# Local stack of a transformer kernel: normed rows transposed behind k, attention's transposes ahead of the wide products, the second value product between scores and output projection

## The chip, the cores and the metric

The kernel runs on one core of a Trainium2 chip. The metric is the device time of one execution in microseconds (us). The engines are TensorE (PE, its weight loads PEld), VectorE (DVE), ScalarE (ACT), GpSimd (POOL) and SyncE (SP), which here only issues transfers. Each engine goes through its own instructions strictly in the order in which they are written, and waits on semaphores for the others.

## What is computed

Four sublayers follow each other on x of shape (4, 1024, 128): full attention, the "local stack", a low-rank attention and a rotary attention with a mixture of experts. The change is in the local stack alone, which is, six layers deep:

```python
for i in range(DEPTH):   # 6
    x = attn_layer(shift_tokens(x), Wqkv[i], q_scale[i], k_scale[i], Wo[i]) + x
    x = ffn_layer(shift_tokens(x), ln_g[i], ln_b[i], W1[i], b1[i], W2[i], b2[i]) + x

def attn_layer(x, Wqkv, qs, ksc, Wo):      # 16 heads of 64
    q, k, v = split(x @ Wqkv)              # 128 -> 3 * 1024
    q = l2norm(q) * qs; k = l2norm(k) * ksc
    q = q*cos*scale + rotate_half(q)*sin*scale
    k = k*cos*inv   + rotate_half(k)*sin*inv
    return local_attention(q, k, v) @ Wo   # windows of 32, each with the one before

def ffn_layer(x, g, bln, W1, b1, W2, b2):
    xn = layernorm(x) * g + bln
    a, gate = split(xn @ W1 + b1)
    return a * gelu(gate) @ W2 + b2
```

## The kernel before

**Tiles and steps.** A layer has four batch rows of 1024 tokens; a batch row has eight tiles of 128 tokens. So there are 6 x 4 = 24 batches of eight steps, 192 steps in all. `Tile_(n, s)` is tile s (0 to 7) of batch n. Each engine has a function `step(now)`, which is called once per step and writes out that engine's instructions: unrolled for the first batch, in a hardware loop over the batches for the rest. The work is pipelined over three steps: `now.a` is the tile whose projections are made in this step, `now.b1` the tile one step back (its q and k are transposed, its scores and exponentials made), `now.b2` the tile two steps back (its weights are transposed, multiplied with v, normalized, projected by Wo and added to the residual).

**The feed-forward part** works on groups of four tiles, spread over four steps by `now.stage = (s - 2) % 4` and at least six steps behind. Stage 0: TensorE transposes x1 (L1709), VectorE takes the moments at the end of its step and asks GpSimd for the root. Stage 1: VectorE's `center` makes xn (L1994), TensorE transposes xn (L1714), ScalarE makes xnT out of it with gain and shift (L1846), TensorE makes three "wide" products (feed_up, L1730, the gates), ScalarE their Gelus (L1822), between a load of the Gelu table (L1859) and one of the Exp table (L1866). Stage 2: three more wide products, each multiplied with its gate by VectorE's `hidden` (L2002). Stage 3: three products with w2 (L1720), then VectorE's `settle_tile` (L2009, L2011). Stage 1 is met at s = 3 and s = 7, stage 3 at s = 1 and s = 5.

**One step, by engine.** TensorE: project 0 and 1 (q), turn_weights (L1638), project 2, turn_qk of q (L1663), mix (weights times v, L1650, with a tiny product of L1645 ahead), project 3, turn_qk of k (L1663), project 4 (first half of v), turn_att (L1673), scores (mask L1684, then L1689), attend_out (output projection, L1700), project 5 (second half of v). Every project is two matmul passes of L1629 of 128x512; a wide product two of L1730. ScalarE: evict (L1790) takes q and k out of PSUM as raw, square (L1795) squares it, copy_weights (L1800), copy_qk (L1806), copy_att (L1811), value (L1817) takes v, fetch (L1782) the next tile's input, and two blocks of eight exponentials (L1830). VectorE: sum of pr and its reciprocal (L1903, L1908), `cosine` 0 and 1 (L1915), normalize (att, L1922), cosine 2, squares (L1930), add_turned 0 (L1960), cosine 3, squares, maxima of the scores (L1966), eight small operations for the inverse root (L1940 to L1954), residual (L1975, L1978), add_turned 1 (L1960). GpSimd: rotate (L1588) twice for q and twice for k, the tail of kT (L1607), scale of q and of k (L1596), in stage 0 the root (L1613) between these two.

**What couples the engines.** pS, one PSUM tile, holds scores and mixed values in turn, pF one that the feed-forward part shares, and pT[0], pT[1] all transposes. Six projections and the wide products take turns in two banks, pA[0] and pA[1]; the order in which they do so is the table FULL (project 0 to 4, then the three wide ones where there are any, then project 5), and wait_bank makes a product wait until the one two places ahead in it has been read.

## Time and profile before

| | us |
|---|---|
| three runs | 7322.0, 7331.09, 7331.83 |
| median | 7331.09 |
| the profiled execution | 7332.8 |
| its span | 7331.1 |

| whole span | busy us | share |
|---|---|---|
| PE | 6201.0 | 85% |
| DVE | 5455.3 | 74% |
| ACT | 4049.9 | 55% |
| POOL | 2425.2 | 33% |

A share is busy time over the span. The local stack lies from about 858 to 4800 us. In a timeline a row gives the start, the length, the engine, the source line, what is written and read, how many instructions are merged, and in square brackets how long the engine sat idle before the first of them and what it had then waited for ("issue": nothing that the profile shows).

### The profile page before, as it was taken

How to read it: one execution, taken by the hardware profiler on the slowest of the kernel's cores; microseconds unless marked ns; L12 is line 12 of the kernel's file. 1: busy time of each engine (PE TensorE's matmuls, PEld its weight loads, DVE VectorE, ACT ScalarE, POOL GpSimd, SP SyncE). 2: the span in 40 equal slices, each digit the busy share in tenths (PEclk: the TensorE clock that was granted, in tenths of full speed). 3: DMA queues.
4: the chain of work that ended last, by engine and by line, in shares of the span. 5: the costliest groups of instructions: out<-in, count | busy, mean ns of one | idle time of the engine just before them, and what ended most of it. 6: DMA issues, size and time to landing. Idle time of an engine off the chain costs nothing. (4 is left out here: it accounts for less than half of the span.)

```text
span 7331.1 us, 213811 instructions
## 1 busy us (share of the span) xinstructions
PE 6201.0 (85%) x80192; PEld 3648.3 (50%) x80192; DVE 5455.3 (74%) x9914; ACT 4049.9 (55%) x8862; POOL 2425.2 (33%) x1545
## 2 busy tenths in 40 slices
PE   6888688888888888888888888868999768888898
PEld 3333355555555555555555555533444433334555
DVE  6655699898998899889889989876555565564444
ACT  3444476667666766676667666654434334443222
POOL 1000355555555555555555555510000000000000
PEclk8888799999999999999999999989999878888999
DMA  2010122222222222222222222223222120001000
GB/s 67 28 30 27 40 54 54 55 69 55 55 66 58 55 57 69 52 55 63 60 54 55 66 58 55 54 92 104 65 69 52 48 54 27 26 26 33 1 0 12
DMA packets 326499, 370.06 MB, mean 50 GB/s; under 512 B 80208, under 2 KB 219600, under 8 KB 325584
## 3 DMA queue, kind: packets, MB, share of 16 engines
q1 hardware_dynamic: 325584, 357.87, 19.1%
q8 instruction: 573, 9.39, 0.6%
q14 instruction: 342, 2.80, 0.1%
HBM read 115.64 MB, written 39.85 MB: 21 GB/s over the span
## 5 line engine op out<-in xcount | busy, mean ns | idle before, releaser
L1588 POOL TENSOR_TENSOR rot_local<-raw_local,tab_local 128x512 f32<-128x512 f32 x768 | 1282.3, 1691 | 380.1 <-ACT raw_local L1790 366.2
L1629 PE MATMUL pA_local<-wqkv_local,xsT_local 128*128 128x512 f32 x2304 | 1190.3, 619 | 107.4 <-ACT vt_local L1817 58.6
L1596 POOL TENSOR_TENSOR qk_local<-qk_local,inv_local 128x1024 f32<-128x1024 f32 x384 | 733.3, 1910 | 1082.6 <-DVE inv_local L1954 899.9
L1915 DVE TENSOR_TENSOR qk_local<-raw_local,tab_local 128x512 f32<-128x512 f32 x768 | 1022.6, 1351 | 2.6 <-ACT raw_local L1790 2.6
L1830 ACT ACTIVATE pr_local<-pS_local,mx_local 128x64 f32<-128x64 f32 x3072 | 676.6, 350 | 388.8 <-DVE mx_local L1966 388.8
L1960 DVE TENSOR_TENSOR qk_local<-qk_local,rot_local 128x1024 f32<-128x1024 f32 x384 | 661.8, 1724 | 6.0
L1790 ACT ACTIVATE raw_local<-pA_local 128x512 f32<-128x512 f32 x768 | 454.7, 641 | 351.2 <-PE pA_local L1629 343.8
L832 DVE TENSOR_REDUCE peaks_low_rank<-ring_low_rank 128x1 f32<-128x512 f32 (+3 forms) x608 | 399.7, 663 | 333.1 <-PE ring_low_rank L717 218.3
L920 ACT ACTIVATE prob_low_rank<-s_low_rank 128x1024 f32<-128x1024 f32 (+3 forms) x384 | 310.9, 811 | 493.6 <-PE s_low_rank L770 266.7
L832 DVE TENSOR_REDUCE peaks_rope<-ring_rope 128x1 f32<-128x512 f32 (+3 forms) x608 | 376.5, 659 | 257.9 <-PE ring_rope L717 213.1
L832 DVE TENSOR_REDUCE peaks_mha<-ring_mha 128x1 f32<-128x512 f32 (+3 forms) x608 | 376.5, 659 | 254.8 <-PE ring_mha L717 212.3
L1629 PEld LDWEIGHTS pA_local<-wqkv_local,xsT_local 128*128 128x128 f32 x2304 | 365.7, 193 | 371.0 <-issue 178.9
L920 ACT ACTIVATE prob_rope<-s_rope 128x1024 f32<-128x1024 f32 (+3 forms) x384 | 306.6, 812 | 386.3 <-PE s_rope L766 208.5
L920 ACT ACTIVATE prob_mha<-s_mha 128x1024 f32<-128x1024 f32 (+3 forms) x384 | 306.7, 812 | 383.6 <-PE s_mha L766 205.3
L1795 ACT ACTIVATE sq_local<-raw_local 128x512 f32<-128x512 f32 x768 | 489.6, 638 | 0.0
L1663 PEld LDWEIGHTS pT_local<-ident,qk_local 128*128 128x128 f32 x3072 | 393.1, 152 | 169.9 <-issue 151.8
L1930 DVE TENSOR_REDUCE ssq_local<-sq_local 128x16 f32<-128x1024 f32 x384 | 464.2, 1209 | 0.0
L1663 PE MATMUL pT_local<-ident,qk_local 128*128 128x128 f32 x3072 | 442.6, 291 | 7.3 <-POOL qk_local L1596 6.1
L1700 PEld LDWEIGHTS pO_local<-aoT_local,wo_local 128*128 128x128 f32 x3072 | 371.0, 192 | 73.2 <-issue 68.1
L766 PE MATMUL s_low_rank<-q_low_rank,k_low_rank 96*128 96x512 bf16 (+7 forms) x1536 | 376.3, 334 | 30.9 <-DMA q_low_rank<-npkT_low_rank 30.7
L714 PE MATMUL ring_low_rank<-k_low_rank,q_low_rank 96*128 96x512 bf16 (+3 forms) x1536 | 367.7, 333 | 20.2 <-DMA k_low_rank<-scratch_low 20.2
L1700 PE MATMUL pO_local<-aoT_local,wo_local 128*128 128x128 f32 x3072 | 381.5, 277 | 0.3 <-issue 0.2
(404 smaller groups left out, 12397.4 us busy)
## 6 DMA issues: line engine op xcount, KB each, us to landing
v_local<-vt_local SPq DMA_DIRECT2D x3072, 64.0 KB
scratch_low<-split_low_rank SPq DMA_DIRECT2D x64, 384.0 KB, 2.6
k_low_rank<-scratch_low SPq DMA_DIRECT2D x128, 128.0 KB
q_low_rank<-scratch_low SPq DMA_DIRECT2D x32, 384.0 KB
k_mha<-scratch_mha SPq DMA_DIRECT2D x96, 96.0 KB
wqkv_local<-in_local_wqkv SPq DMA_DIRECT2D x36, 256.0 KB, 2.9
k_rope<-scratch_mha SPq DMA_DIRECT2D x96, 96.0 KB
q_low_rank<-scratch_low SPq DMA_DIRECT2D x32, 256.0 KB
```

The lines of the kernel that those rows point to most:

```text
L832: dve.reduce_max(peaks[:, part, h:h + len(segs), qt % CH], src[:, 0:len(segs) * wide].rearrange("p (a b) -> p a b", b=wide), AX.X).then_in ...
L920: act.activation(prob[s % 4][:, :, off:CW], s2[s % 2][:, :, off:CW], ACT.Exp).then_inc(exped.sem, 1)
L1588: ins_ = pool.tensor_tensor(ro[:, :, m * half:(m + 1) * half], rw[:, :, (1 - m) * half:(2 - m) * half], sine, ALU.mult)
L1596: pool.tensor_tensor(part, part, inv[:, m, :].unsqueeze(2).broadcast_to([P, H, DH]), ALU.mult).then_inc(scaled[m].sem, 1)
L1629: pe.matmul(bank_of(now, "p", j)[:], xsT[a.s % 4][:, 0:P], wqkv[:, j * CW:(j + 1) * CW], start=True, stop=True) \
L1663: ins_ = pe.transpose(pT[p // 4][:, p % 4, :], src[:, p, :], c.ident[:])
L1700: ins_ = pe.matmul(pO[:, 0:P], wo[:, p, :], aoT[:, p, :], start=p == 0, stop=p == HP - 1)
L1795: act.activation(sq[:, j, :], raw[:, j, :], ACT.Square).then_inc(sq_ready.sem, 1)
L1830: ins_ = act.activation(pr[:, p, h, :], pS[:, h, p, :], ACT.Exp, bias=mx[:, h * HP + p:h * HP + p + 1])
L1915: dve.tensor_tensor(qk[a.s % 2][:, j, :].rearrange("p (h d) -> p h d", d=DH), raw[:, j, :].rearrange("p (h d) -> p h d", d=DH), table, ALU ...
L1930: dve.reduce_sum(ssq[:, m, :], sq[:, 2 * m:2 * m + 2, :].rearrange("p a (h d) -> p (a h) d", d=DH), AX.X) \
L1960: dve.tensor_tensor(q, q, rot[:, 2 * m:2 * m + 2, :], ALU.add).then_inc(added[m].sem, 1)
```

## The change

Only the order inside `step` of TensorE and of ScalarE is changed; no instruction is added or dropped, and banks are given out as before.

- TensorE: the transposes of the feed-forward part (feed_first of stages 0 and 1) go from ahead of q's transposes to behind k's. Attention's transposes (turn_att) go ahead of the first two wide products (stages 1 and 2). Project 5 goes from the end of the step to behind the scores and the third wide product, ahead of the products with w2 (stage 3) and of the output projection.
- ScalarE: xnT goes behind the third square, copy_att ahead of the Gelu table and the Gelus, and the second value copy ahead of both blocks of exponentials.

```diff
@@ TensorE, step @@
                 if a:
                     project_(now, 2)
-                if now.g and now.stage < 2:
-                    feed_first(now)
                 if b1:
                     turn_qk(b1, 0)
...
                 if b1:
                     turn_qk(b1, 1)
+                if now.g and now.stage < 2:
+                    feed_first(now)
                 if a:
                     project_(now, 4)
                 wide = now.g and now.stage in (1, 2)
+                if b2:
+                    turn_att(now)
                 if wide:
                     feed_up(now, 0)
                     feed_up(now, 1)
-                if b2:
-                    turn_att(now)
                 if b1:
                     scores(b1)
                 if wide:
                     feed_up(now, 2)
+                if a:
+                    project_(now, 5)
                 if now.g and now.stage == 3:
                     feed_first(now)
                 if b2:
                     attend_out(b2)
-                if a:
-                    project_(now, 5)
@@ ScalarE, step @@
                     square(a, 0)
-                if g and now.stage == 1:
-                    need(act, nT_done, g, 1)
-                    need(act, ffn_in, Layer(g.layer), 16 * 6)
-                    act.activation(xnT[:], pF[:], ACT.Identity, scale=gain[:], bias=shift_[:]).then_inc(xnT_ready.sem, 1)
                 if b1:
                     copy_qk(b1, 0)
...
                     square(a, 2)
+                if g and now.stage == 1:
+                    need(act, nT_done, g, 1)
+                    need(act, ffn_in, Layer(g.layer), 16 * 6)
+                    act.activation(xnT[:], pF[:], ACT.Identity, scale=gain[:], bias=shift_[:]).then_inc(xnT_ready.sem, 1)
+                if a:
                     value(now, 0)
                     square(a, 3)
-                if g and now.stage == 1:
-                    act.preload_act_table(ACT.Gelu)
-                    gelu(now, 0)
-                    gelu(now, 1)
                 if b2:
                     copy_att(b2)
                 if g and now.stage == 1:
-                    gelu(now, 2)
+                    act.preload_act_table(ACT.Gelu)
+                    for f in range(NF):
+                        gelu(now, f)
                     act.preload_act_table(ACT.Exp)
...
-                if b1:
-                    exponentials(b1, 0)
                 if a:
                     value(now, 1)
                 if b1:
+                    exponentials(b1, 0)
                     exponentials(b1, 1)
```

TensorE in a step of stage 1 (the last of the first batch), from project 2 to the scores; before:

```order
959 L1629 MATMUL pA_local<-wqkv_local,xsT_local 128x512
960 L1714 MATMUL pF_local<-ident,xn_local 128x128 x4
961 L1663 MATMUL pT_local<-ident,qk_local 128x128 x8
962 L1645 MATMUL pS_local<-identb 128x2
963 L1650 MATMUL pS_local<-v_1_local,PT_local 32x64 x64
964 L1629 MATMUL pA_local<-wqkv_local,xsT_local 128x512
965 L1663 MATMUL pT_local<-ident,qk_local 128x128 x8
966 L1629 MATMUL pA_local<-wqkv_local,xsT_local 128x512
967 L1730 MATMUL pA_local<-xnT_local,w_local 128x512 x2
968 L1673 MATMUL pT_local<-ident,att_local 128x128 x8
```

The same stretch in the changed kernel:

```order
964 L1629 MATMUL pA_local<-wqkv_local,xsT_local 128x512
965 L1663 MATMUL pT_local<-ident,qk_local 128x128 x8
966 L1645 MATMUL pS_local<-identb 128x2
967 L1650 MATMUL pS_local<-v_1_local,PT_local 32x64 x64
968 L1629 MATMUL pA_local<-wqkv_local,xsT_local 128x512
969 L1663 MATMUL pT_local<-ident,qk_local 128x128 x8
970 L1714 MATMUL pF_local<-ident,xn_local 128x128 x4
971 L1629 MATMUL pA_local<-wqkv_local,xsT_local 128x512
972 L1673 MATMUL pT_local<-ident,att_local 128x128 x8
973 L1730 MATMUL pA_local<-xnT_local,w_local 128x512 x2
```

The four transposes of xn moved past the q transposes, the value product (L1650), project 3 and the k transposes, and attention's transposes past two wide products.

ScalarE in the same step, from the k copies to the fetch; before:

```order
332 L1806 ACTIVATE kT_local<-pT_local 128x4x128 x2
333 L1795 ACTIVATE sq_local<-raw_local 128x512
334 L1817 ACTIVATE vt_local<-pA_local 128x512
335 L1795 ACTIVATE sq_local<-raw_local 128x512
336 L1859 ACT_TABLE_LOAD
337 L1822 ACTIVATE gate_local<-pA_local,b_local 128x512 x2
338 L1811 ACTIVATE aoT_local<-pT_local 128x512 x2
339 L1822 ACTIVATE gate_local<-pA_local,b_local 128x512
340 L1866 ACT_TABLE_LOAD
341 L1782 ACTIVATE xsT_local<-stream 128x129
```

and changed:

```order
325 L1806 ACTIVATE kT_local<-pT_local 128x4x128 x2
326 L1795 ACTIVATE sq_local<-raw_local 128x512
327 L1855 ACTIVATE xnT_local<-pF_local,shift_local,gain_local 128x512
328 L1817 ACTIVATE vt_local<-pA_local 128x512
329 L1795 ACTIVATE sq_local<-raw_local 128x512
330 L1811 ACTIVATE aoT_local<-pT_local 128x512 x2
331 L1862 ACT_TABLE_LOAD
332 L1822 ACTIVATE gate_local<-pA_local,b_local 128x512 x3
333 L1865 ACT_TABLE_LOAD
334 L1782 ACTIVATE xsT_local<-stream 128x129
```

xnT comes here from ahead of the q copies, and the copies of attention's transposes stand ahead of the table and all three Gelus.

## Rows read from the trace of the kernel before

**Rows 1.** Stretch table, local stack: length, busy PE, PEld, DVE, ACT, POOL, clock.

```profile
858.00:4800.00 3942.00, 3397.25 (x62496) 2251.53 (x62496) 3527.16 (x5673) 2722.12 (x7008) 2287.25 (x1392) 0.97 0.23 58
```

**Rows 2.** List of waits: who waited for whom, us in total, times, longest.

```profile
PE pF_local L1714 <- DVE xn_local L1994: 200.0, 48, 4.6
```

**Rows 3.** VectorE's timeline, stage 1 at s = 7 and the start of the next step.

```profile
2615.32 2.65 DVE L1915 TENSOR_TENSOR qk_local<-raw_local,tab_local 128x512 f32<-128x512 f32 x2
2619.87 1.29 DVE L1922 TENSOR_TENSOR att_local<-pS_local,tot_local 128x512 f32<-128x512 f32 x2 [1.90 <-PE pS_local L1650]
2621.07 0.68 DVE L1915 TENSOR_TENSOR qk_local<-raw_local,tab_local 128x512 f32<-128x512 f32 x1
...
2623.95 1.75 DVE L1915 TENSOR_TENSOR qk_local<-raw_local,tab_local 128x512 f32<-128x512 f32 x1
...
2628.65 1.29 DVE L1966 TENSOR_REDUCE mx_local<-pS_local 128x8 f32<-128x512 f32 x2 [1.81 <-PE pS_local L1689]
...
2635.81 1.22 DVE L1903 TENSOR_REDUCE tot_local<-pr_local 128x16 f32<-128x1024 f32 x1 [0.91 <-ACT pr_local L1830]
```

**Rows 4.** TensorE's timeline in the same step.

```profile
2615.45 0.92 PE L1714 MATMUL pF_local<-ident,xn_local 128*128 128x128 f32 x4 [4.08 <-DVE xn_local L1994]
...
2618.01 1.81 PE L1650 MATMUL pS_local<-v_local,PT_local 64*32 64x64 f32 x128
...
2620.72 1.04 PE L1663 MATMUL pT_local<-ident,qk_local 128*128 128x128 f32 x8
...
2628.20 0.31 PE L1689 MATMUL pS_local<-kT_local,qT_local 64*32 64x64 f32 x5 [0.78 <-issue]
...
2629.40 1.95 PE L1700 MATMUL pO_local<-aoT_local,wo_local 128*128 128x128 f32 x16
...
2633.85 1.98 PE L1629 MATMUL pA_local<-wqkv_local,xsT_local 128*128 128x512 f32 x4 [1.64 <-issue]
```

**Rows 5.** GpSimd's timeline in the same step: scale of k.

```profile
2613.84 1.91 POOL L1596 TENSOR_TENSOR qk_local<-qk_local,inv_local 128x1024 f32<-128x1024 f32 x1
```

**Rows 6.** ScalarE's timeline at the end of the same step.

```profile
2630.31 1.28 ACT L1866 ACT_TABLE_LOAD   x1
...
2633.39 0.65 ACT L1817 ACTIVATE vt_local<-pA_local 128x512 f32<-128x512 f32 x1
2633.87 1.81 ACT L1830 ACTIVATE pr_local<-pS_local,mx_local 128x64 f32<-128x64 f32 x8
```

**Rows 7.** VectorE's and GpSimd's timelines at s = 5: cosines 2 and 3, rotations.

```profile
2741.12 1.78 DVE L1915 TENSOR_TENSOR qk_local<-raw_local,tab_local 128x512 f32<-128x512 f32 x1
...
2745.08 1.21 DVE L1915 TENSOR_TENSOR qk_local<-raw_local,tab_local 128x512 f32<-128x512 f32 x1
...
2737.61 6.43 POOL L1588 TENSOR_TENSOR rot_local<-raw_local,tab_local 128x512 f32<-128x512 f32 x4
```

**Rows 8.** VectorE's timeline, the batch's other stage 1 (s = 3): its waits.

```profile
2700.99 1.29 DVE L1922 TENSOR_TENSOR att_local<-pS_local,tot_local 128x512 f32<-128x512 f32 x2 [1.64 <-PE pS_local L1650]
...
2709.09 1.29 DVE L1966 TENSOR_REDUCE mx_local<-pS_local 128x8 f32<-128x512 f32 x2 [1.07 <-PE pS_local L1689]
...
2715.97 1.22 DVE L1903 TENSOR_REDUCE tot_local<-pr_local 128x16 f32<-128x1024 f32 x1 [0.86 <-ACT pr_local L1830]
```

**Rows 9.** Timelines of TensorE and VectorE in stages 3 and 0.

```profile
2666.32 0.46 PE L1689 MATMUL pS_local<-kT_local,qT_local 64*32 64x64 f32 x33 [1.10 <-issue]
2666.71 2.84 PE L1720 MATMUL pF_local<-gate_local,w_local 128*128 128x512 f32 x6
...
2676.32 0.60 PE L1709 MATMUL pF_local<-ident,x_local 128*128 128x128 f32 x4
...
2670.14 0.74 DVE L2009 SCALAR_TENSOR_TENSOR stream<-pF_local,b_local,x_local 64x512 f32 x1
...
2674.51 1.22 DVE L1903 TENSOR_REDUCE tot_local<-pr_local 128x16 f32<-128x1024 f32 x1 [0.97 <-ACT pr_local L1830]
...
2758.84 1.29 DVE L1922 TENSOR_TENSOR att_local<-pS_local,tot_local 128x512 f32<-128x512 f32 x2 [0.70 <-PE pS_local L1650]
```

## The prediction

> **What bounds the kernel now.** I read the stretch table first, for the local stack alone, since the change touches nothing else [rows 1]. It takes 3942 us for 24 batches of eight steps, 164 us a batch. VectorE is busy for 3527.16 us of it (89%), TensorE for 3397.25 (86%), ScalarE for 2722.12 and GpSimd for 2287.25. So VectorE is the nearest thing to a bound, and all it could ever give back is its idle time, 3942 - 3527 = 415 us. Next the list of waits [rows 2]: TensorE stands 200.0 us in 48 waits, 4.17 us each, ahead of the transposes of the normed rows, for VectorE's xn. That wait comes once in four steps, in stage 1. A TensorE wait costs something only if VectorE runs dry behind it, so the third view is VectorE's timeline in such a step [rows 3]. It runs dry three times: 1.90 us for the value product (pS), 1.81 for the scores, 0.91 for the exponentials. TensorE's timeline tells why [rows 4]: it sits 4.08 us with turn_qk, mix and the second value product queued behind a transpose that they don't need. The other stage-1 step of a batch shows the same with 1.64, 1.07 and 0.86 us [rows 8].
>
> **Stage 1 after the change, step that starts near 2606 us.** Nothing that VectorE does before xn is moved: the two cosine products end at 2615.32 + 2.65 = 2617.97. TensorE now goes from project 2 straight to turn_qk(0), mix and project 3, which need nothing of xn, some 4 us earlier; from the end of project 2 (2615.45 - 4.08 = 2611.37) the q transposes and mix take 0.9 and 1.8, so mix is done near 2614.2, long before 2617.97, and the 1.90 us wait goes. What is late next is the k transposition: its source is scaled by GpSimd at 2613.84 + 1.91 = 2615.75, call it X [rows 5]. xn is done by then, so its transposes, now behind k's, wait for nothing.
>
> The queue behind X on TensorE: from turn_qk(1) at 2620.72 to the end of the scores at 2628.20 + 0.31 = 2628.51 took 7.79 us, 0.78 of it a hole with the releaser "issue" [rows 4]. The xn transposes (0.92) are put into it, some 0.9, and attention's transposes meet att about 0.4 too soon (att is ready at 2617.97 + 1.29 = X + 3.5). With 0.1 of hand-over the scores end at X + 9.2 and the third wide product at X + 10.1 (0.89, from 2628.51 to the output projection at 2629.40). The Gelu table and Gelus 0 and 1 now stand behind the copy of attention's transposes, which comes near X + 4 and takes a microsecond; table 1.28 and two Gelus end near X + 7.7, ahead of X + 9.2, so that is hidden by the scores; without this cover the copy would cost its microsecond. (A Gelu of 128x512 I take like the value copy of that size, 0.65.) Then on ScalarE [rows 6]: Gelu 2 0.65, table 1.28, the fetch, a quarter of that size, 0.2, value 0.65 (its product is over at X + 11.0, so it doesn't wait), and two blocks of exponentials (1.81 a row, 3.5 together as they overlap): X + 16.4 = 2632.1.
>
> VectorE's own path: between the cosine products and the next sum of pr it idled 1.90 + 1.81 + 0.91 = 4.62 of 17.84 us (2617.97 to 2635.81), so its work is 13.2. One thing gets dearer. The third cosine product took 0.68 where GpSimd stood still [rows 3], but 1.78 where GpSimd's four rotations ran in one row of 6.43 us; the fourth then took 1.21 [rows 7] where this step's took 1.75 [rows 3]. With the earlier raw 3, GpSimd will rotate without a pause in stage 1 too: +1.10 - 0.55 = +0.55. VectorE is then ready at 2617.97 + 13.2 + 0.55 = 2631.7. The later of the two, 2632.1, counts: 2635.81 - 2632.1 = 3.7 us. TensorE's loop turns over here, with 1.64 us of issue [rows 4], and its first two products then end about 0.2 behind the exponentials, so 3.5 us.
>
> The Trainium skill bears on that dearer product ("SBUF — State Buffer", "Who interferes with whom"): a VectorE instruction with two SBUF inputs and a GpSimd instruction that reads SBUF can't run together, the second one waits until the first is through. The trace agrees with 0.68 against 1.78 us; had the two shared freely, the 0.55 would be nil and the forecast 24 x 0.55 = 13 us lower (only the other stage-1 step, below, is set by VectorE).
>
> **Stage 1, the other step.** The same without an issue hole and without the loop's turn: ScalarE's path is 0.78 shorter and doesn't decide; VectorE gets back 1.64 + 1.07 + 0.86 - 0.55 = 3.0 us [rows 8].
>
> **Stage 3 and 0.** In stage 3 the second product goes ahead of the three w2 products (2.84 in all) and the output projection. Scores end at 2666.32 + 0.46 = 2666.78; + 0.89 + 2.84 gives 2670.5, while settle_tile started at 2670.14, so VectorE loses 0.4, and residual another 0.2 behind the output projection (+1.8). Against it the exponentials no longer wait behind value(1) that waited for that product: the wait of 0.97 before the sum of pr goes [rows 9]. 0.97 - 0.6: net 0.3; in the batch's other stage-3 step VectorE has no wait ahead of the next sum of pr to give back; I put it at nil. In stage 0 the transposes of x1 (0.60) [rows 9] leave the way of mix: 0.1 in one step of the batch, 0.6 of a wait of 0.70 in the other. Sum 1.0 us a batch. The output projection's consumer in all stages: it now ends 0.89 + 1.95 = 2.8 us after the scores where no w2 products are between, and VectorE does the maxima and eight small operations for its inverse first, up to 3.36 us after the scores (2666.78 to 2670.14 [rows 9]), so residual doesn't wait, by a margin of 0.5. Stage 2 puts attention's transposes ahead of two wide products; their users (hidden) come later on VectorE: nothing. The product ahead of the output projection delays the first block of exponentials by its value copy and frees the second: equal within 0.3, and the sum of pr in those steps was not waiting. Nothing is added or taken away; GpSimd's and SP's queues keep their order, and the window transfers of v start a little sooner.
>
> **Sum.** 3.5 + 3.0 + 1.0 = 7.5 us a batch, 24 batches: 180 us. The profiled execution has 7332.8 us (span 7331.1), the median of the runs is 7331.09, so the offset is nil: 7331 - 180 = 7151, say 7150. Bounds for what isn't seen: issue holes. The rows show 0.78 and 1.10 us inside the score products of two steps of one batch; the first stands behind the long wait of stage 1, which may have shortened it. If a hole like the 1.10 of [rows 9] falls on the path in each of the 48 stage-1 steps with no slack, 53 us are lost; if the holes now on the path (0.78 and 1.10, once a batch each) drift under slack, 45 are won. So 7105 to 7204 around 7151; as its own range I take 7100 to 7200.
>
> **Rivals.**
> *Half.* After 7.5 us a batch VectorE (147) and TensorE (142) would be busy for 94% and 90% of 156.5 us; at such a load every small slip counts, and the two mechanisms above (holes, the shared port) can hit four steps a batch instead of two. With 4 us a batch lost: 7331 - 84 = 7247. For it: margins of 0.4 to 0.5 us. Against: each wait removed has a direct cause.
> *The port takes all.* If the dearer cosine came in all steps where rotations have a pause now (7 of 8, 168 steps at 1.10 = 185 us) without the cheaper fourth, nothing is left: 7331. Against: only raw 3 of stage 1 comes much earlier. The same section of the Trainium skill says that issue order decides who blocks; by it alone either engine may be the loser.
> *Slower.* The second product ahead of the output projection makes ScalarE take value(1) before any exponential. If the product is held up in its bank, or VectorE follows the scores at once, each exponential block comes up to 0.89 + 0.65 = 1.5 us later, TensorE's turn_weights with it, in the 144 steps outside stage 1: 216 us against the 180, 7331 + 36 = 7367. It decides from 1.25 us a step. Against: before, value(1) waited for the same product between the blocks, so the second block ended no earlier.
> *More.* VectorE would still be idle for 415 - 180 = 235 us; if a quarter of that goes too, since every wait behind TensorE gets shorter, it is 59 us more: 7092.
>
> **Numbers.** Forecast (7100 to 7200) 0.60, half (7200 to 7300, around 7247) 0.22, more 0.07, nothing left 0.05, slower 0.06. Range 7090 to 7275: it leaves out a quarter of "half" (0.055), nothing left, slower, and some of "more" (0.03), together 0.195. A difference of 0.2% (15 us) is about what can be told from none; faster than that 0.89, within 0.05, slower 0.06.
>
> **What would show it.** TensorE's wait for xn (200 us) close to nil, the transposes right behind those of k; VectorE's waits in stage 1 for the value product and the scores gone; the third cosine product of stage 1 at 1.78; a wait of about 0.4 ahead of settle_tile in one stage-3 step; ScalarE's chain of Gelu, table, value, exponentials setting the end of one stage 1. Wrong would be: stage-1 steps shortened by under 2 us, holes above 1.5 us in them, or residual waiting for the output projection.

## The result and the profile after

The changed kernel takes 7095.55 us (median of four runs, 7084.34 to 7103.78), the kernel before 7331.46 beside it: ratio 0.9677, 95% interval 0.9662 to 0.9691. That is 236 us less, where 180 were forecast. From the first sum of pr (L1903, now L1901) to the last write of settle_tile the local stack takes 3909 us in the trace before and 3678 in the trace after, so 231 of the 236 us lie inside it. The stretch table, with the stack's end set 236 us earlier than in [rows 1]:

```profile
858.00:4564.00 3706.00, 3276.23 (x62482) 2199.68 (x62483) 3520.74 (x5671) 2719.50 (x7006) 2322.19 (x1398) 0.99 0.25 62
```

3942 us have become 3706. VectorE's work is the same (3527 before, 3521 now); its idle time went from 415 to 185 us, and that 230 is nearly the whole difference. VectorE is now busy for 95% of the stretch. From the list of waits over the program (who waited for whom, us, times, longest), first two lines of the kernel before, then six of the changed one:

```profile
DVE att_local L1922 <- PE pS_local L1650: 155.1, 135, 2.7
DVE mx_local L1966 <- PE pS_local L1689: 75.2, 72, 1.9
```

```profile
PE pF_local L1714 <- DVE xn_local L1992: 4.6, 1, 4.6
PE pT_local L1663 <- POOL qk_local L1596: 42.5, 28, 5.3
PE pT_local L1673 <- DVE att_local L1920: 36.3, 51, 2.8
DVE att_local L1920 <- PE pS_local L1650: 35.1, 39, 3.1
DVE stream L2007 <- PE pF_local L1720: 18.9, 25, 3.3
DVE mx_local L1964 <- PE pS_local L1689: 7.7, 16, 1.0
```

TensorE's 200.0 us for xn are gone but for one wait at the end of the stack, and with them most of VectorE's waits for the value product (155.1 to 35.1) and for the scores (75.2 to 7.7). Three waits are new or longer, and small: TensorE for GpSimd's scaled k (42.5, before 6.1), TensorE for att (36.3), and VectorE for the w2 products ahead of settle_tile (18.9, before 6.8).

One thing more changed with the order, and the forecast doesn't speak of it: TensorE's granted clock. Over the stack it rises from 0.97 to 0.99 of full speed, and the difference lies above all in stage 1. In the kernel before, right behind the 4.08 us in which TensorE stood waiting for xn, the clock was at 0.50 (1.2 GHz in place of 2.4) for some 3 us. The stretch table (the clock is the third number from the end) for 3 us there, and for the same step of the changed kernel:

```profile
2616.00:2619.00 3.00, 3.00 (x84) 2.80 (x87) 1.97 (x2) 2.20 (x4) 3.00 (x2) 0.50 0.00 0
2514.00:2541.00 27.00, 21.75 (x347) 13.85 (x345) 25.29 (x53) 21.61 (x58) 15.84 (x10) 1.00 0.26 61
```

It was so in most stage-1 steps: the transposes of xn took 421 ns each (median of 192) before and take 273 now.

```profile
L1714 PE MATMUL pF_local<-ident,xn_local x192: 272/421/477, 987.9 to 4786.4; 128*128 128x128 f32 x192
L1714 PE MATMUL pF_local<-ident,xn_local x192: 272/273/475, 989.4 to 4559.7; 128*128 128x128 f32 x192
```

In the step of [rows 4] the four transposes of xn took 0.92 us and the value product 1.81; in the changed kernel 0.60 and 1.62. Those of q, between them, took 1.92 and now 1.04. The three differences add up to 1.4 us; as an estimate, that is what the lower clock cost of the 1.90 us that VectorE waited for the value product, and the rest is the wait for xn itself. The new order removes both, and no run here takes them apart.

This is the stage-1 step at s = 7 again. VectorE's timeline, answering to [rows 3] (rows between are left out at "..."):

```profile
2520.89 1.22 DVE L1901 TENSOR_REDUCE tot_local<-pr_local 128x16 f32<-128x1024 f32 x1
...
2523.51 2.66 DVE L1913 TENSOR_TENSOR qk_local<-raw_local,tab_local 128x512 f32<-128x512 f32 x2
2526.09 1.28 DVE L1920 TENSOR_TENSOR att_local<-pS_local,tot_local 128x512 f32<-128x512 f32 x2
2527.29 1.79 DVE L1913 TENSOR_TENSOR qk_local<-raw_local,tab_local 128x512 f32<-128x512 f32 x1
...
2531.26 1.21 DVE L1913 TENSOR_TENSOR qk_local<-raw_local,tab_local 128x512 f32<-128x512 f32 x1
...
2533.53 1.27 DVE L1964 TENSOR_REDUCE mx_local<-pS_local 128x8 f32<-128x512 f32 x2
...
2537.24 2.52 DVE L1958 TENSOR_TENSOR qk_local<-qk_local,rot_local 128x1024 f32<-128x1024 f32 x1
2540.46 1.22 DVE L1901 TENSOR_REDUCE tot_local<-pr_local 128x16 f32<-128x1024 f32 x1 [0.70 <-issue]
```

No brackets behind the att and the mx rows: the waits of 1.90 and 1.81 us are gone. From the sum of pr to the next it is 19.57 us. The third cosine product has gone from 0.68 to 1.79 and the fourth from 1.75 to 1.21. TensorE's timeline, answering to [rows 4]:

```profile
2519.88 1.62 PE L1650 MATMUL pS_local<-v_local,PT_local 64*32 64x64 f32 x128
2521.43 1.13 PE L1629 MATMUL pA_local<-wqkv_local,xsT_local 128*128 128x512 f32 x2
2524.00 1.09 PE L1663 MATMUL pT_local<-ident,qk_local 128*128 128x128 f32 x8 [1.44 <-POOL qk_local L1596]
2524.93 0.60 PE L1714 MATMUL pF_local<-ident,xn_local 128*128 128x128 f32 x4
2525.36 1.02 PE L1629 MATMUL pA_local<-wqkv_local,xsT_local 128*128 128x512 f32 x2
2526.90 1.25 PE L1673 MATMUL pT_local<-ident,att_local 128*128 128x128 f32 x8 [0.51 <-DVE att_local L1920]
```

The value product runs while VectorE is still at xn. The wait now stands ahead of k's transposes, 1.44 us for GpSimd's scale (in place of 4.08), and the xn transposes follow without one. GpSimd and ScalarE in the same step, answering to [rows 5] and [rows 6]:

```profile
2522.03 1.91 POOL L1596 TENSOR_TENSOR qk_local<-qk_local,inv_local 128x1024 f32<-128x1024 f32 x1
2523.89 6.31 POOL L1588 TENSOR_TENSOR rot_local<-raw_local,tab_local 128x512 f32<-128x512 f32 x4
```

```profile
2533.03 0.69 ACT L1822 ACTIVATE gate_local<-pA_local,b_local 128x512 f32<-128x512 f32 x1 [1.50 <-PE pA_local L1730]
2533.74 1.28 ACT L1865 ACT_TABLE_LOAD   x1
...
2535.73 3.38 ACT L1830 ACTIVATE pr_local<-pS_local,mx_local 128x64 f32<-128x64 f32 x16
```

GpSimd rotates four times without a pause. The exponentials end at 2539.11, before VectorE's addition, which ends at 2539.76.

For all steps of a kind I took the mean time from one sum of pr to the next, over 21 of the 24 batches of the two traces:

| s | 0 | 1 | 2 | 3 | 4 | 5 | 6 | 7 | batch |
|---|---|---|---|---|---|---|---|---|---|
| before | 19.05 | 19.86 | 19.65 | 22.20 | 19.72 | 18.12 | 20.05 | 24.25 | 162.9 |
| after | 19.15 | 19.30 | 19.22 | 18.59 | 19.20 | 18.07 | 19.40 | 20.47 | 153.4 |

Stage 1 (s = 3 and 7) gave 3.6 and 3.8 us, the six others 2.1 together.

### The profile page after: what moved, and what is told of

Same layout as the page of the kernel before. It is cut to its first block and busy times, and to the rows that moved or that the text cites. A ratio compares the mean times of both kernels' runs of the same rounds, so it can differ in the third digit from the quotient of the medians.

```text
span 7094.9 us, 213811 instructions
## 1 busy us (share of the span) xinstructions
PE 6087.0 (86%) x80192; PEld 3598.2 (51%) x80192; DVE 5451.4 (77%) x9914; ACT 4048.9 (57%) x8862; POOL 2458.7 (35%) x1545
## 5 line engine op out<-in xcount | busy, mean ns | idle before, releaser
L1913 DVE TENSOR_TENSOR qk_local<-raw_local,tab_local 128x512 f32<-128x512 f32 x768 | 1036.6, 1369 | 4.1 <-ACT raw_local L1790 4.1
L1830 ACT ACTIVATE pr_local<-pS_local,mx_local 128x64 f32<-128x64 f32 x3072 | 650.4, 368 | 69.2 <-DVE mx_local L1964 69.1
L1663 PEld LDWEIGHTS pT_local<-ident,qk_local 128*128 128x128 f32 x3072 | 362.0, 143 | 270.7 <-issue 166.7
L1817 ACT ACTIVATE vt_local<-pA_local 128x512 f32<-128x512 f32 x384 | 230.5, 600 | 391.6 <-PE pA_local L1629 391.2
L1663 PE MATMUL pT_local<-ident,qk_local 128*128 128x128 f32 x3072 | 412.2, 277 | 45.8 <-POOL qk_local L1596 42.5
L1650 PE MATMUL pS_local<-v_local,PT_local 64*32 64x64 f32 x24576 | 306.5, 226 | 108.3 <-issue 108.3
```

The costliest lines, as they stand in the source:

```text
L1663: ins_ = pe.transpose(pT[p // 4][:, p % 4, :], src[:, p, :], c.ident[:])
L1830: ins_ = act.activation(pr[:, p, h, :], pS[:, h, p, :], ACT.Exp, bias=mx[:, h * HP + p:h * HP + p + 1])
L1913: dve.tensor_tensor(qk[a.s % 2][:, j, :].rearrange("p (h d) -> p h d", d=DH), raw[:, j, :].rearrange("p (h d) -> p h d", d=DH), table, ALU ...
```

## The experiments

Twelve kernels ran in three groups; those of a group share the chip and the runs of the kernel before. That kernel's median lies between 7315 and 7331 us from group to group, so kernels of different groups are compared by their ratio to it, and a gain in us is one less the ratio, times that median. The first three kernels each make one part of the change alone.

**a_only.** The kernel before, with this part:

```diff
@@ TensorE @@
-                if now.g and now.stage < 2:
-                    feed_first(now)
                 if b1:
                     turn_qk(b1, 0)
...
                 if b1:
                     turn_qk(b1, 1)
+                if now.g and now.stage < 2:
+                    feed_first(now)
@@ ScalarE @@
the activation to xnT: from ahead of copy_qk(b1, 0) to behind square(a, 2)
```

> The kernel before with the first part alone: the transposes of the feed-forward part behind those of k (TensorE), xnT behind the third square (ScalarE). Theory 1: this part carries the change. Stage 1 gives back 3.5 and 3.0 us a batch and stage 0 some 0.7, so 24 x 7.2 = 173 us and, with the third of the excess over the forecast that may belong here, 175 to 215 us: 7116 to 7156 us, ratio 0.971 to 0.976. Rival: the parts pay only together, since in stage 1 the first wide product now waits for xnT, which ScalarE makes late; then half, 85 to 115 us, ratio 0.984 to 0.988.

Measured: 7136.82 us against 7315.15, ratio 0.9754 (0.9738 to 0.9770): 180 us. Theory 1 holds, the parts need not go together. At s = 3 and 7 the mean step falls to 18.67 and 20.34 us, as in the whole change. The transposes of xn take 273 ns here too, while in b_only and c_only they still take 409 and 421, so whatever the lower clock had cost came back with this part. Of the 0.7 us a batch that the forecast gave to stage 0, little is here: the step at s = 6 goes from 20.05 to 19.98 us and VectorE's wait for the value product in it from 0.84 to 0.68.

**b_only.** The kernel before, with this part:

```diff
@@ TensorE @@
+                if b2:
+                    turn_att(now)
                 if wide:
                     feed_up(now, 0)
                     feed_up(now, 1)
-                if b2:
-                    turn_att(now)
@@ ScalarE @@
+                if b2:
+                    copy_att(b2)
                 if g and now.stage == 1:
                     act.preload_act_table(ACT.Gelu)
-                    gelu(now, 0)
-                    gelu(now, 1)
-                if b2:
-                    copy_att(b2)
-                if g and now.stage == 1:
-                    gelu(now, 2)
+                    for f in range(NF):
+                        gelu(now, f)
                     act.preload_act_table(ACT.Exp)
```

> The kernel before with the second part alone: attention's transposes ahead of the first two wide products, their copies ahead of the Gelu table. Theory 1: nothing to gain while stage 1 starts late, since neither stands on the path to the exponentials: within 0.2% of before. Rival: the Gelus come 1.1 us later and the third wide product waits for its bank, in 48 steps: up to 50 us slower, ratio 1.007.

Measured: 7296.32 against 7315.15, 0.9973 (0.9962 to 0.9983): 20 us faster. Neither theory: it isn't nothing, and it isn't a loss. VectorE's mean wait for the scores at s = 3 fell from 1.05 to 0.60 us and at s = 7 from 1.59 to 1.41, its wait for the value product at s = 7 from 2.06 to 1.81. Which of the two moved instructions does it, no run here shows.

**c_only.** The kernel before, with this part:

```diff
@@ TensorE @@
                 if wide:
                     feed_up(now, 2)
+                if a:
+                    project_(now, 5)
                 if now.g and now.stage == 3:
                     feed_first(now)
                 if b2:
                     attend_out(b2)
-                if a:
-                    project_(now, 5)
@@ ScalarE @@
-                if b1:
-                    exponentials(b1, 0)
                 if a:
                     value(now, 1)
                 if b1:
+                    exponentials(b1, 0)
                     exponentials(b1, 1)
```

> The kernel before with the third part alone: second value product ahead of the w2 products and of the output projection, its copy ahead of both blocks of exponentials. Theory 1: one wait of 0.97 us a batch for 0.6 lost ahead of settle_tile, net 0.3 a batch: 7 us, ratio 0.999. Rival: the excess of the result over the forecast (56 us) is here, because several waits for exponentials and the products of the next step come earlier than I reckoned: 30 to 60 us, ratio 0.992 to 0.996. A slower kernel (1.005 and more) would speak for exponentials held back by the value copy.

Measured: 7283.87 against 7315.15, 0.9954 (0.9937 to 0.9970): 34 us. The rival: much of the excess over the forecast is here. By the mean steps of the traces it has two main places, s = 1 (19.86 to 19.17 us) and s = 6 (20.05 to 19.34), and two lesser ones, s = 2 and s = 4 (0.35 and 0.2). At s = 1 VectorE's wait of 1.09 us for exponentials goes, one of 0.59 ahead of settle_tile comes, as forecast, and the wait for the value product falls by 0.2. At s = 6 it is the turn from a stage 3 into stage 0. TensorE's timeline of the kernel before:

```profile
2752.67 1.09 PE L1638 MATMUL pT_local<-ident,pr_local 128*128 128x128 f32 x8 [0.52 <-ACT pr_local L1830]
```

and of c_only, in the same step, with VectorE's row of it below:

```profile
2731.59 1.88 PE L1629 MATMUL pA_local<-wqkv_local,xsT_local 128*128 128x512 f32 x4
2733.32 1.04 PE L1638 MATMUL pT_local<-ident,pr_local 128*128 128x128 f32 x8
```

```profile
2737.06 2.82 DVE L1914 TENSOR_TENSOR qk_local<-raw_local,tab_local 128x512 f32<-128x512 f32 x2
2739.91 1.29 DVE L1921 TENSOR_TENSOR att_local<-pS_local,tot_local 128x512 f32<-128x512 f32 x2
```

The weights' transposes don't wait for exponentials in this step any longer, and only two projections, not three, stand between the output projection and them. They start 2.28 us ahead of the sum of pr (2735.60), where it was 1.18 (2753.85), and with them comes the value product: the 0.70 us of [rows 9] ahead of att are gone, though the transposes of x1 are still where they were. The three single parts add up: 180 + 20 + 34 = 234, the whole change 236, which is closer than their intervals (12 us either way for the first and third).

**add_first.** The changed kernel, and on VectorE:

```diff
                 if a:
+                    add_turned(a, 1)
                     roots(a)
                 if g and now.stage == 3:
                     settle_tile(g)
                 if b2_:
                     residual(b2_)
-                if a:
-                    add_turned(a, 1)
```

> The changed kernel, and VectorE does the addition for k (add_turned 1) ahead of the eight small operations of the inverse root and of residual, where it has no GpSimd instruction beside it, instead of behind them, where it takes 2.52 us beside GpSimd's scale of q in place of 1.22. Theory 1 (VectorE, at 95% in the local stack, is now the bound, and 1.3 us of it in some 165 of 192 steps is the wait for the shared read port): VectorE's work falls by 1.3 us a step and the time by half to all of it, 100 to 210 us, 6885 to 6995. Rival (the chain over GpSimd's two scales to k's transposes sets the step): the inverse root comes 1.2 us later, both scales run behind it back to back and end where they did, so nothing is won: 7095, or up to 1.2 us a step lost, 7325 at most.

Measured: 7037.33 against 7315.15, 0.9623 (0.9605 to 0.9641). Its addition for k at the end of the step that answers to the one above, and the next sum:

```profile
2499.45 1.21 DVE L1958 TENSOR_TENSOR qk_local<-qk_local,rot_local 128x1024 f32<-128x1024 f32 x1
...
2506.20 1.22 DVE L1901 TENSOR_REDUCE tot_local<-pr_local 128x16 f32<-128x1024 f32 x1 [3.37 <-issue]
```

1.21 in place of 2.52, and it is beside no GpSimd instruction. The groups by line (count, busy us, mean ns) of the changed kernel, additions and cosine products:

```profile
L1913 DVE TENSOR_TENSOR qk_local<-raw_local,tab_local 128x512 f32<-128x512 f32 x768 | 1036.6, 1369 | 4.1 <-ACT raw_local L1790 4.1
L1958 DVE TENSOR_TENSOR qk_local<-qk_local,rot_local 128x1024 f32<-128x1024 f32 x384 | 657.0, 1711 | 5.9
```

and of add_first:

```profile
L1913 DVE TENSOR_TENSOR qk_local<-raw_local,tab_local 128x512 f32<-128x512 f32 x768 | 1068.1, 1410 | 3.0 <-ACT raw_local L1790 3.0
L1958 DVE TENSOR_TENSOR qk_local<-qk_local,rot_local 128x1024 f32<-128x1024 f32 x384 | 470.0, 1224 | 0.9 <-POOL rot_local L1588 0.8
```

VectorE loses 187.0 us in one group and gets 31.5 back in the other, and over the whole program it is busy for 5305.0 us in place of 5451.4: 146 us less work. The time fell by much less. The changed kernel wasn't in this group; by the ratios (0.9677 and 0.9692 for it) the gain is 40 to 50 us, and in the third group below, on one chip, 46 us (7043.22 against 7089.53). The rest is idle time, most of it at the ends of the stage-1 steps, as the 3.37 us show: the exponentials there ended at 2504.5, 1.7 us after VectorE had run out of work at 2502.83, and the loop's turn took another 1.7. So theory 1 is right on what gets cheaper and wrong on the size: half of the saved work was its lower end, about a third was measured.

**after_again, root_last, both, all_three.** The changed kernel once more, then on GpSimd in stage 0:

```diff
-                if now.g and now.stage == 0:
-                    need(pool, root_asked, now.g, 1)
-                    pool.tensor_tensor(... ALU.pow).then_inc(root_given.sem, 1)
                 if a:
                     scale(a, 1)
+                if now.g and now.stage == 0:
+                    need(pool, root_asked, now.g, 1)
+                    pool.tensor_tensor(... ALU.pow).then_inc(root_given.sem, 1)
```

in root_last alone, in `both` with add_first's edit, in all_three also with this one on TensorE and ScalarE:

```diff
-                if a:
+                if a and now.stage != 3:
                     project_(now, 5)
                 if now.g and now.stage == 3:
                     feed_first(now)
+                if a and now.stage == 3:
+                    project_(now, 5)
...
-                if a:
+                if a and now.stage != 3:
                     value(now, 1)
                 if b1:
                     exponentials(b1, 0)
+                if a and now.stage == 3:
+                    value(now, 1)
+                if b1:
                     exponentials(b1, 1)
```

> The changed kernel unchanged, as the measure for the three beside it on the same chip. Expected 0.968 of the kernel before, within 0.002; nothing is told apart by it.

> The changed kernel, with GpSimd's root of the feed-forward part (L1613) behind its scale of k in stage 0 instead of ahead of it. The root can't start before VectorE's moments anyway, so it comes at the same time, but the scale of k no longer stands behind it: X, the end of that scale in stage 1, comes some 3 us earlier. Theory 1 (X sets the end of the exponentials in the stage 1 at s = 7, where VectorE still waits 0.66 us): that wait goes and TensorE's 1.44 us wait for the k source too; VectorE's work then decides, so 0.6 to 0.9 us a batch, 15 to 22 us, ratio to after 0.997 to 0.998. Rival (the stages are already bound by VectorE alone, X counts for nothing): the same time within 0.1%.

> The kernel with the addition for k ahead of the inverse root (add_first) and also GpSimd's root behind the scale of k. In add_first VectorE waits 1.76 and 2.23 us for exponentials at the ends of its two stage-1 steps, 4 us a batch. Theory 1 (that is the chain from X, which add_first made late by its later inverse root): both waits go, some 3 to 4 us a batch, 70 to 95 us below add_first: about 6945 to 6970. Rival (the exponentials are late because of ScalarE's own row of Gelus, table loads and copies): X earlier changes nothing, add_first's 7037 within 20 us.

> As the one before, and in stage 3 alone the w2 products go ahead of the second value product, and the value copy between the blocks of exponentials, as before the change. Theory 1 (the wait of 0.60 us ahead of settle_tile at s = 1 is caused by this product ahead of w2): that wait goes, 0.4 to 0.6 us a batch, 10 to 15 us. Rival: the wait for exponentials that stood there before the change (1.09 us at s = 1) comes back in its place, and it is the same or up to 12 us slower.

Measured, against 7318.43: after_again 7096.39, 0.9692 (0.9669 to 0.9714); root_last 7186.41, 0.9814 (0.9789 to 0.9839); both 7136.28, 0.9752 (0.9731 to 0.9773); all_three 7145.90, 0.9765 (0.9742 to 0.9788). root_last is 90 us slower than the changed kernel, and neither of my theories had that. Its timelines where stage 0 turns into stage 1 at s = 7, VectorE first, then GpSimd, then TensorE:

```profile
2551.99 1.05 DVE L67 TENSOR_TENSOR work_local<-stats_local 128x4 f32<-128x4 f32 x1
...
2556.45 3.24 DVE L1913 TENSOR_TENSOR qk_local<-raw_local,tab_local 128x512 f32<-128x512 f32 x2
```

```profile
2551.11 1.91 POOL L1596 TENSOR_TENSOR qk_local<-qk_local,inv_local 128x1024 f32<-128x1024 f32 x1 [1.16 <-DVE qk_local L1958]
2554.00 1.01 POOL L1615 TENSOR_TENSOR work_local<-work_local,minus_half 128x4 f32<-128x4 f32 x1 [0.99 <-DVE work_local L1987]
2554.98 5.83 POOL L1588 TENSOR_TENSOR rot_local<-raw_local,tab_local 128x512 f32<-128x512 f32 x4
```

```profile
2556.60 0.65 PE L1714 MATMUL pF_local<-ident,xn_local 128*128 128x128 f32 x4 [1.19 <-DVE xn_local L1992]
...
2560.42 1.25 PE L1673 MATMUL pT_local<-ident,att_local 128*128 128x128 f32 x8 [2.31 <-DVE att_local L1920]
```

The scale of k came 3 us earlier, as meant, and ran beside VectorE's moments. A product of 128x4, which takes 0.17 us otherwise, took 1.05 until the scale was through, and the rotations that also came earlier made the first two cosine products 3.24 in place of 2.66. It is so in all 48 stage-0 steps; the groups by line of the changed kernel and of root_last:

```profile
L67 DVE TENSOR_TENSOR work_local<-stats_local 128x4 f32<-128x4 f32 x48 | 8.0, 167 | 1.7
L67 DVE TENSOR_TENSOR work_local<-stats_local 128x4 f32<-128x4 f32 x48 | 49.4, 1028 | 1.7
```

That alone is 41 of the 90 us: the steps at s = 2 and 6 are each 0.9 us longer on the mean. Those at s = 3 and 7 are longer by 0.8 each: xn and att are late, and TensorE waits 1.19 and 2.31 us for them, where it had waited 1.44 for the scale and 0.51 for att. GpSimd's root, by waiting, had kept the scale out of VectorE's way. Theory 1 fails: X 3 us earlier won nothing. But X came earlier only together with these meetings, so what it would give without them isn't shown.

`both` was expected at 6945 to 6970 us by one theory and within 20 us of add_first by the other, and neither holds: 0.9752 is some 100 us slower than add_first's 0.9623 (0.9609 in the third group). VectorE's work is up again, from 5305.0 to 5368.3 us, and its mean wait for exponentials at the end of the step at s = 3 is 2.11 us, in add_first 1.76, so an earlier X doesn't take that wait away.

all_three differs from `both` by the order in stage 3 alone, and isn't told from it (7145.90 and 7136.28, intervals that overlap). It was to remove the wait ahead of settle_tile (0.60 us on the mean at s = 1 in the changed kernel), but `both` has none left either, since VectorE's addition for k now stands ahead of settle_tile; so this run doesn't test the first theory. At s = 6 VectorE's wait for the value product is 0.69 in place of 0.33: with the second value product behind the w2 products that wait comes back, as in the kernel before.

**add_first_again, fetch_early, stage0_back, rot_small.** fetch_early is add_first with ScalarE's fetch between copy_att and the Gelu table. stage0_back is the changed kernel with this on TensorE:

```diff
                     project_(now, 2)
+                if now.g and now.stage == 0:
+                    feed_first(now)
                 if b1:
                     turn_qk(b1, 0)
...
-                if now.g and now.stage < 2:
+                if now.g and now.stage == 1:
                     feed_first(now)
```

rot_small is the changed kernel with GpSimd's rotations of k over one of the 16 heads (and rot cleared once at the start), so the k that it computes lacks its rotated part in the other 15:

```diff
+                    few = slice(0, 1 if op else H)
-                    ins_ = pool.tensor_tensor(ro[:, :, ...], rw[:, :, ...], sine, ALU.mult)
+                    ins_ = pool.tensor_tensor(ro[:, few, ...], rw[:, few, ...], sine[:, few, :], ALU.mult)
```

> The kernel with the addition for k ahead of the inverse root once more, as the measure on this chip: 0.962 of the kernel before, within 0.002, and 0.006 below the changed kernel.

> add_first, and ScalarE's fetch of the next tile's input stands ahead of the Gelu table's load in place of behind the load of the Exp table. Theory 1 (in stage 1 the chain scores, third wide product, Gelu 2, Exp table, fetch, value, exponentials sets the step, and ScalarE stands idle for 2.2 us ahead of Gelu 2): the fetch of 0.3 us moves into that idle time, 0.3 us in 48 steps: 14 us below add_first, ratio between the two 0.998. Rival (the chain is set elsewhere): no difference.

> The changed kernel with the transposes of x1 in stage 0 back ahead of q's transposes; only those of xn stay behind k's. Theory 1 (the wait of 0.70 to 0.84 us in the stage 0 at s = 6 is gone by the second value product's new place alone, since turn_weights comes an us earlier there, as in c_only; so the move in stage 0 has nothing left to give): within 0.2% of the changed kernel, 0.967 to 0.971 of before. Rival (the forecast's term: these 0.6 us of transposes are what the wait was): 0.6 us a batch or more come back, 14 to 24 us, 0.970 to 0.973.

> The changed kernel with GpSimd's two rotations for k cut down to one head of 16, so that they read almost nothing (the k that comes out lacks its rotated part; the work left out is GpSimd's alone, some 3.4 us a step). VectorE's own work is the same. Theory 1 (VectorE's cosine products 2 and 3 pay for the read port that these rotations hold): they fall from 1.79 and 1.21 us in stage 1, and 0.68 and 1.77 in most other steps, to 0.68 each, about 1.1 us a step, 8.8 a batch, and since VectorE is the bound most of it shows in the time: 120 to 210 us below 7095. Rival (products are slow for another reason, or VectorE isn't the bound): under 30 us.

Measured, against 7330.13: add_first_again 7043.22, 0.9609 (0.9592 to 0.9625); fetch_early 7041.73, 0.9617 (0.9596 to 0.9638); stage0_back 7089.53, 0.9682 (0.9664 to 0.9700); rot_small 6998.73, 0.9552 (0.9532 to 0.9571).

add_first beats the kernel before in both groups, and the changed kernel (here stage0_back, which is the same in time) by 46 us. fetch_early is not told from it: its stage-1 steps are 0.40 and 0.28 us shorter in the trace than those of add_first_again, which would be the expected 14 us or so, but the two traces of add_first differ by 0.2 in these steps, and the intervals are wider than 14 us. stage0_back's 0.9682 is the same as the changed kernel's 0.9677 and 0.9692, so the move of x1's transposes in stage 0 has nothing of its own to give once the third part is there. rot_small's cosine products, by line:

```profile
L1914 DVE TENSOR_TENSOR qk_local<-raw_local,tab_local 128x512 f32<-128x512 f32 x768 | 794.1, 1053 | 3.5 <-ACT raw_local L1791 3.4
```

242 us less than in the changed kernel, while what VectorE computes is the same: that is what two of GpSimd's four rotations cost it. The time fell by 91 us (6998.73 against stage0_back's 7089.53), under 40% of it, and less than the 120 I had set as the lower end.

## Why the prediction was right, and where it missed

**The time.** 7095.55 us lies inside the range of 7090 to 7275, but near its lower edge, and below the 7100 to 7200 that I had given to the forecast itself. The gain was 236 us, 56 more than the sum: stage 1 was right to within 1 us a batch, and the parts that I had put at nothing or nearly so made up most of the rest.

**The bound.** The time came from VectorE's idle time, as said: 230 us of idle time less, work unchanged.

**Stage 1 at s = 7.** Forecast 3.7 less 0.2, so 3.5 us; in the sampled batch the step went from 23.11 to 19.57, 3.54 us, and 3.8 on the mean. But the reason for this number missed in one step. "The later of the two, 2632.1, counts", ScalarE's path from X + 16.4, was put too late. X fell at 2522.03 + 1.91 = 2523.94, and the exponentials ended at 2539.11, X + 15.2. The hole of 0.78 us that I had kept in the scores wasn't there, and the xn transposes, charged at 0.9 from a row at the lower clock, held up the queue for 0.43 (2524.93 to 2525.36). VectorE's own path, forecast as 13.2 + 0.55 = 13.75 us behind the two cosine products, took 2539.76 - 2526.17 = 13.6, and was the later one; then came 0.70 us of the loop's turn on VectorE itself. Two errors of half a microsecond cancelled, ScalarE's path put too late and the loop's turn at 0.2 in place of 0.70; that the sum came out at 3.5 is luck to this extent.

**The dearer cosine product.** Forecast 1.78 and 1.21; measured 1.79 and 1.21. I had left out that the addition for q gets cheaper (its mean at s = 3 goes from 1.36 to 1.21 us), so the toll of the step is 0.4 rather than 0.55. Of a loss of 26 us over all 48 steps VectorE's sum shows nothing: the cosine products rose by 14.0 us (1022.6 to 1036.6), other instructions fell by as much and more. That GpSimd is what makes such products dear is shown most clearly by rot_small's 242 us, and by root_last, where a product of 128x4 ended at 2553.04 with GpSimd's scale, which ended at 2553.02. By the Trainium skill ("SBUF — State Buffer", "Who interferes with whom") the second of two such instructions, each reading SBUF and VectorE's with two inputs there, waits until the first is through; the traces agree with it.

**Stage 1 at s = 3.** Forecast 3.0, measured 3.6 on the mean. The sampled batch had 3.57 us of waits where the mean had 3.80, and the toll was too high; what is left of the difference, some 0.2 us, I can't place.

**The third part.** This is the step that failed most: "equal within 0.3, and the sum of pr in those steps was not waiting". True of the sum, but I asked only whether VectorE waited for the exponentials, not who else did. [Rows 9] has the 0.70 us wait for the value product; behind it stood TensorE's 0.52 us for exponentials and a third projection ahead of the weights' transposes, and both went with the product's move. The one gain that I did forecast here, 0.3 us a batch at s = 1, came as 0.7. Forecast for the whole part 7 us; measured 34.

**Stage 0.** "0.6 of a wait of 0.70 in the other", from x1's transposes leaving the way of mix, failed too: in a_only the wait at s = 6 is still 0.68 us, c_only removes it without moving them, and putting them back (stage0_back) costs nothing.

**The second part.** Forecast nothing, measured 20 us. With the third part's 27 more than forecast and the first's 7 that makes 54, and the result was 55 us below the forecast time of 7151.

**settle_tile.** Forecast a wait of 0.4 us at s = 1; it is there:

```profile
2575.05 0.74 DVE L2007 SCALAR_TENSOR_TENSOR stream<-pF_local,b_local,x_local 64x512 f32 x1 [0.69 <-PE pF_local L1720]
```

0.69 in this batch, 0.60 on the mean. residual didn't wait.

**The rivals.** "Half" and "the port takes all" didn't come: only stage 1's products got dearer. "Slower" had its mechanism in plain view, since ScalarE now waits 391.2 us for value products and before 120.2 (the line holds both halves; in c_only, where only the second moved, it is 328.2):

```profile
ACT vt_local L1817 <- PE pA_local L1629: 391.2, 150, 6.0
```

but, as said against it, the second block of exponentials ends no later. In c_only the first exponential starts 1.3 us later at s = 0 and 4, yet the last one ends, counted from the sum of pr, at 18.0 us where it was 18.1 (s = 0), 18.5 where it was 18.9 (s = 4), 16.9 where it was 19.8 (s = 1), 15.4 where it was 16.6 (s = 6).

"More", with its chance of 0.07, was the right direction and nearly the right number: a quarter of the remaining idle time, 59 us, would have been 7092, and 7095.55 came. The quarter was a guess, so that the number fits is luck. Its reason, waits shortened everywhere behind TensorE, is near to what the third part did.

## What to carry to other kernels

Take a wait of the engine that isn't the bound seriously only through the idle time that it gives the bound, and then ask for each moved producer who all waits for it: here much of the gain that I missed lay behind TensorE's wait for the exponentials, not VectorE's. Look at the granted clock where TensorE has stood waiting: a duration read from there is too long for a place where it doesn't wait. When an engine is at 95%, its saved work isn't all saved time: 146 to 150 us less of VectorE's work gave 46, and 232 less (5449.1 to 5217.0 in rot_small) gave 91. In add_first the rest went into waits at the ends of stage 1, where ScalarE's exponentials came last. And before an instruction of GpSimd is moved earlier, look at what VectorE does at that moment: the wait that seems to be in the way may be what keeps the two apart.

## What I had not expected of the hardware

- TensorE ran at half its clock (0.50 granted, 2616 to 2619 us) right behind its 4.08 us wait for xn, and not in the same step of the changed kernel (1.00), where its longest wait ahead of the scores is 1.44 us.
- A VectorE product of 128x4 waited 0.9 us for a GpSimd multiplication of 128x1024 that had started before it (1.05 against 0.17 us, 1.03 on the mean of 48); in root_last such meetings, at the moments and at the first cosine products, are what its trace shows as new, and the kernel was 90 us slower.
- The hole of "issue" in TensorE's score product at s = 7 (0.78 us before) isn't in the sampled step after the change, while the one at s = 1 stayed, 1.10 before and 1.09 after, behind the same 95th product:

```profile
2568.45 1.19 PE L1689 MATMUL pS_local<-kT_local,qT_local 64*32 64x64 f32 x95
2570.73 0.46 PE L1689 MATMUL pS_local<-kT_local,qT_local 64*32 64x64 f32 x33 [1.09 <-issue]
```

  Why there, no run here says.
